# Grouped index loads, split row transfers and streamed TensorE passes in a two-layer graph kernel

**Profiler page.** How to read it: one execution, slowest core, us unless ns; L and a number is a source line. 1 busy time by engine, 2 the same in 40 slices (tenths; PEclk the granted TensorE clock), 3 DMA queues, 4 the chain that set the end, 5 groups by cost and what they waited for, 6 DMA issues and landing times. The chain is left out here.

```text
span 8937.1 us, 135501 instructions
## 1 busy us (share of the span) xinstructions
PE 6984.5 (78%) x34208; PEld 5262.4 (59%) x34209; DVE 3769.4 (42%) x6759; ACT 4052.3 (45%) x8652; POOL 4637.4 (52%) x4907
## 2 busy tenths in 40 slices
PE   6777777777777777777777887878787877887877
PEld 4556565565565655665565555655555555655556
DVE  4334444343343443444344444444444444444444
ACT  4444444444444444444434444444444444444443
POOL 4555555555555555555435555555555555555554
PEclk8888888888888888888868888888888888888888
DMA  3222221121221221222111111111111111111111
GB/s 84 42 41 43 43 44 41 42 43 42 43 42 41 43 43 41 43 43 45 40 31 33 34 33 32 34 34 35 32 35 34 33 33 33 34 34 34 34 32 33
DMA packets 602848, 348.15 MB, mean 39 GB/s; under 512 B 292053, under 2 KB 560428, under 8 KB 602558
## 3 DMA queue, kind: packets, MB, share of 16 engines
q0 software_dynamic: 156000, 162.10, 9.9%
q1 hardware_dynamic: 446596, 185.61, 8.8%
q10 hardware_dynamic: 218, 0.05, 0.0%
HBM read 338.84 MB, written 8.39 MB: 39 GB/s over the span
## 5 line engine op out<-in xcount | busy, mean ns | idle before, releaser
L790 PE MATMUL bank<-part_high,owner_hot 125*128 125x512 f32 (+1 forms) x9625 | 4319.4, 454 | 367.1 <-issue 263.7
L790 PE MATMUL bank<-part_low,owner_hot 125*128 125x512 f32 (+1 forms) x9625 | 3850.8, 414 | 179.6 <-issue 173.2
L777 POOL DMA_INDIRECT gathered<-projected_rows,index x2500 | 2367.2, 947 | 2140.7 <-DMA index<-in_src_cols 885.8
L777 POOL DMA_INDIRECT gathered<-hidden_rows,index x2375 | 2245.7, 946 | 1976.3 <-DMA index<-in_src_cols 1034.5
L790 PEld LDWEIGHTS bank<-part_high,owner_hot 125*128 125x128 f32 x9625 | 2067.6, 215 | 1027.5 <-issue 511.9
L790 PEld LDWEIGHTS bank<-part_low,owner_hot 125*128 125x128 f32 x9625 | 2062.1, 214 | 792.2 <-issue 434.2
L878 ACT ACTIVATE owner_hot<-owner_in,minus_piece 125x256 fp32r<-125x256 f32 (+2 forms) x5250 | 2080.2, 477 | 29.0 <-DMA owner_in<-owner_rows 19.5
L995 DVE SCALAR_TENSOR_TENSOR placed_rows<-window_f,places,bank 128x512 f32<-128x512 f32 x1375 | 1022.4, 744 | 2018.1 <-remote 850.1
L903 ACT ACTIVATE message<-gathered 128x384 f32<-128x384 f32 (+1 forms) x1250 | 530.8, 425 | 2332.1 <-DVE gathered L1031 1842.3
L810 PE MATMUL bank<-w_edge,edge_r 128*128 128x480 f32 x1250 | 790.4, 720 | 1003.3 <-ACT edge_r L890 678.6
L1037 DVE TENSOR_TENSOR sums<-sums,bank 97x64 f32 (+1 forms) x1250 | 266.5, 213 | 2912.7 <-remote 2338.9
(11 more groups left out here) (104 smaller groups left out, 774.9 us busy)
## 6 DMA issues: line engine op xcount, KB each, us to landing
edge_r<-in_edge SPq DMA_DIRECT2D x625, 80.0 KB
owner_in<-owner_rows SPq DMA_DIRECT2D x375, 128.0 KB
gathered<-projected_rows,index POOLq DMA_INDIRECT x2500
gathered<-hidden_rows,index POOLq DMA_INDIRECT x2375
edge_r<-in_edge SPq DMA_DIRECT2D x625, 40.0 KB
owner_in<-owner_rows SPq DMA_DIRECT2D x125, 192.0 KB
index<-in_src_cols SPq DMA_DIRECT2D x1250, 2.5 KB
owner_in<-owner_rows SPq DMA_DIRECT2D x250, 64.0 KB
```

The source lines that it names most:

```text
L777: pool.indirect_dma_start(gathered_rows(k, row)[:, t, :], None, table, bass.IndirectOffsetOnAxis(ap=index[k][:, t:t + 1], axis=0)).then_in ...
L790: last = nc.tensor.matmul(bank[pick_home[n]][:, 0:(b.stop - b.start) * D], pick_hot(n, j), part[0:NP, b, :].rearrange("p b f -> p (b f)"), ...
```

**Old kernel.**

| what | value |
|---|---|
| median time | 8921.69 us |
| profiled execution, own time / span | 8938.87 / 8937.1 us |
| TensorE busy | 6984.5 us (78%) |
| GpSimd busy | 4637.4 us (52%) |
| ScalarE busy / VectorE busy | 4052.3 / 3769.4 us |
| mean granted TensorE clock | 0.857 |
| DMA packets, under 512 B | 602848, 292053 |
| waits of gathers (L777) for the index DMA | 1920.4 us |

**Task.**

```python
h = jnp.maximum(_layernorm(x), 0.0)
# layer 0: m = relu(concat(h[src], edge16) @ w1a + b1a) @ w1b + b1b; mean over dst;
#          x = x + relu(concat(h, mean) @ w2a + b2a) @ w2b + b2b
h = jnp.maximum(_layernorm(x), 0.0)
# layer 1: m = relu(h[src] + edge32); x = x + (1 + eps) * h + segment_sum(m, dst)
```

**Patch.** Five things. The index loads of slots 0 to 2 and of 3 and 4 become one DMA each, sent when the last slot of its group is added. Row transfers of 125 partitions are split into 112 and 13. TensorE gets extra products (`stream_passes`, results unused) after layer 0's last scatter, in the node update and around the final transposes. The second normalisation's steps end at blocks 20, 40, 60, 80, 92, 100 in place of every 20. `finish` moves into the last edge block, and the far-window check of layer 1 moves ahead of its near windows. The core of the diff:

```diff
+INDEX_SLOTS = ((0, 1, 2), (3, 4))
+    DRAIN_PASSES, BATCH_PASSES = 24, 2
+    LATE_ENDS = (20, 40, 60, 80, 92, 100)
+    SPLIT_ROWS = (slice(0, 112), slice(112, NP))
-        index = [sb(f"index{k}", [P, TILES], I32) for k in range(SLOTS)]
+        index_group = [sb(f"index{g}", [P, len(slots), TILES], I32) for g, slots in enumerate(INDEX_SLOTS)]
+        index = [index_group[g][:, n, :] for g, slots in enumerate(INDEX_SLOTS) for n in range(len(slots))]
+        def move_rows(engine, to, of, done):
+            for rows in SPLIT_ROWS:
+                engine.dma_start(to(rows), of(rows)).then_inc(done, 16)
...
-                            sp.wait_ge(added, SLOTS * i + (k + SLOTS + 1))
+                            if layer or k in [slots[-1] for slots in INDEX_SLOTS]:
+                                sp.wait_ge(added, SLOTS * i + (k + SLOTS + 1))
                             if layer:
                                 load_edges(k, i + 1)
-                            sp.dma_start(index[k][:, :],
-                                         src_cols[:, bass.ds(SLOTS * i + (k + SLOTS), 1), :].rearrange(
-                                             "p o t -> p (o t)")).then_inc(index_in[layer][k], 16)
+                            for g, slots in enumerate(INDEX_SLOTS):
+                                if k == slots[-1]:
+                                    sp.dma_start(index_group[g][:, :, :],
+                                                 src_cols[:, bass.ds(SLOTS * i + (slots[0] + SLOTS), len(slots)), :]
+                                                 ).then_inc(index_in[layer][g], 16)
...
-                            pool.wait_ge(index_in[layer][k], 16 * i + 16)
+                            for g, slots in enumerate(INDEX_SLOTS):
+                                if k == slots[0]:
+                                    pool.wait_ge(index_in[layer][g], 16 * i + 16)
...
+                    if layer == 0:
+                        stream_passes(pick_home[0], DRAIN_PASSES)
+                    else:
+                        stream_passes(OUT_BANKS, BATCH_PASSES)
+                        pe.wait_ge(summed, SLOTS * ITERS + SLOTS)
+                        for q in range(OUT_BATCHES):
+                            if q >= OUT_BANKS:
+                                pe.wait_ge(joined, q - OUT_BANKS + 1)
+                            for j in range(OUT_BATCH):
+                                last = nc.tensor.transpose(bank[q % OUT_BANKS][0:NP, j * D:(j + 1) * D],
+                                                           sums[0:D, q * OUT_BATCH + j:N:BLOCKS], ident[0:D, 0:D])
+                            last.then_inc(turned, 1)
+                            if q + 1 < OUT_BATCHES:
+                                stream_passes(OUT_BANKS, BATCH_PASSES)
...
+        def stream_passes(home, passes):
+            for _ in range(passes):
+                nc.tensor.matmul(bank[home][:, 0:PIECE * D],
+                                 part_high[0:NP, 0:GROUP, :].rearrange("p b f -> p (b f)"),
+                                 part_high[0:NP, 0:PIECE, :].rearrange("p b f -> p (b f)"), start=True, stop=True)
...
                         if q + AHEAD < BATCHES:
                             mean(q + AHEAD)
+                            stream_passes(OUTPUT + 2, BATCH_PASSES)
...
         with ExitStack() as scope:
+            sum_far_windows(1)
             sum_near_windows(1, scope)
-            sum_far_windows(1)
-        finish()
```

More of the change, by code:

```diff
@@ L86, in gnn_kernel @@
     OUT_BATCHES = BLOCKS // OUT_BATCH
+    OUT_BANKS = 7
+    DRAIN_PASSES, BATCH_PASSES = 24, 2
+    LATE_ENDS = (20, 40, 60, 80, 92, 100)
     PLACES = ITERS * PICK_ROWS
     WIDES = 3
+    SPLIT_ROWS = (slice(0, 112), slice(112, NP))
+    assert ITERS == NP
     assert NP * BLOCKS == N and ITERS * SLOTS == CHUNKS and LN_BLOCKS * LN_STEPS == BLOCKS
@@ L93, in gnn_kernel @@
     assert PIECE * D <= PSUM_COLS and EDGE_ROWS < PICK_ROW
-    assert LN_BLOCKS // BATCH >= 3 and PAIRS * NP <= PSUM_COLS and OUT_BATCH * OUT_BATCHES == BLOCKS
+    assert all(end % BATCH == 0 for end in LATE_ENDS) and LATE_ENDS[-1] == BLOCKS and PAIRS * NP <= PSUM_COLS and OUT_BATCH * OUT_BATCHES == BLOCKS
     projected_rows = nc.dram_tensor("projected_rows", [N, H1], F32, kind="Internal").ap()
@@ L163, in gnn_kernel @@
         bank = [ctx.enter_context(nc.psum_tensor(f"bank{k}", [P, PSUM_COLS], F32)) for k in range(8)]
-        index_in = [[sem(f"index_in{layer}_{k}") for k in range(SLOTS)] for layer in range(2)]
+        index_in = [[sem(f"index_in{layer}_{g}") for g in range(len(INDEX_SLOTS))] for layer in range(2)]
+        gathers_in = [[sem(f"gather_in{layer}_{k}") for k in range(SLOTS)] for layer in range(2)]
         bounds_in = sem("bounds_in")
@@ L234, in split_semaphores, with centre @@
             return {name: sem(f"{name}{layer}") for name in ("masked", "high_copied", "split")}
-        def centre(dve, step, s):
-            b = ln_blocks(step)
+        def centre(dve, step, s, blocks_of=ln_blocks):
+            b = blocks_of(step)
             mean, total = stats[0:NP, 0, b], stats[0:NP, 1, b]
@@ L246, in centre, with add_squares, scale @@
                                     ALU.subtract).then_inc(s["centred"], 1)
-        def add_squares(dve, squares, step, s):
+        def add_squares(dve, squares, step, s, blocks_of=ln_blocks):
             dve.wait_ge(s["squared"], step + 1)
-            nc.vector.tensor_reduce(stats[0:NP, 1, ln_blocks(step)], squares[0:NP, :, :], AX.X,
+            b = blocks_of(step)
+            nc.vector.tensor_reduce(stats[0:NP, 1, b], squares[0:NP, 0:b.stop - b.start, :], AX.X,
                                     ALU.add).then_inc(s["spreads"], 1)
-        def scale(dve, step, s):
-            b = ln_blocks(step)
+        def scale(dve, step, s, blocks_of=ln_blocks):
+            b = blocks_of(step)
             inverse_root = stats[0:NP, 3, b]
@@ L264, in scale, with square, root @@
                                            op1=ALU.mult).then_inc(s["normed"], 1)
-        def square(act, squares, step, s):
+        def square(act, squares, step, s, blocks_of=ln_blocks):
             act.wait_ge(s["centred"], step + 1)
-            nc.scalar.activation(squares[0:NP, :, :], hidden[0:NP, ln_blocks(step), :], ACT.Square
+            b = blocks_of(step)
+            nc.scalar.activation(squares[0:NP, 0:b.stop - b.start, :], hidden[0:NP, b, :], ACT.Square
                                  ).then_inc(s["squared"], 1)
-        def root(act, step, s):
-            b = ln_blocks(step)
+        def root(act, step, s, blocks_of=ln_blocks):
+            b = blocks_of(step)
             act.wait_ge(s["spreads"], step + 1)
@@ L309, in load_first_indices @@
         def load_first_indices(sp, layer):
-            for k in range(SLOTS):
-                sp.dma_start(index[k][:, :], src_cols[:, k, :]).then_inc(index_in[layer][k], 16)
+            for g, slots in enumerate(INDEX_SLOTS):
+                sp.dma_start(index_group[g][:, :, :], src_cols[:, slots[0]:slots[-1] + 1, :]
+                             ).then_inc(index_in[layer][g], 16)
         def groups_of(step):
@@ L378, in load_nodes @@
                     def load_nodes(step):
-                        sp.dma_start(nodes[0:NP, ln_blocks(step), :], x_view[:, ln_blocks(step), :]
-                                     ).then_inc(x_in[step], 16)
+                        move_rows(sp, lambda rows: nodes[rows, ln_blocks(step), :],
+                                  lambda rows: x_view[rows, ln_blocks(step), :], x_in[step])
                     for step in range(LEAD + 1):
@@ L399, in _ @@
                         sp.wait_ge(done, count)
-                        sp.dma_start(projected_view[:, g * GROUP:(g + 1) * GROUP, :],
-                                     projected[0:NP, g % ROW_SLOTS, :, :]).then_inc(rows_out[g % ROW_SLOTS], 16)
+                        move_rows(sp, lambda rows: projected_view[rows, g * GROUP:(g + 1) * GROUP, :],
+                                  lambda rows: projected[rows, g % ROW_SLOTS, :, :], rows_out[g % ROW_SLOTS])
                         if g % STEP_GROUPS == 2:
                             k = g // STEP_GROUPS
-                            sp.dma_start(by_iter[0:ITERS, k, :], dst_rows[:, k, :]).then_inc(rows_in, 16)
+                            move_rows(sp, lambda rows: by_iter[rows, k, :], lambda rows: dst_rows[rows, k, :], rows_in)
                         if g == TURN_CODES_AFTER + 1:
                             sp.wait_ge(codes_copied, 2)
-                            sp.dma_start(owner_rows, owner_in[0:ITERS, :, :]).then_inc(owners_out, 16)
+                            move_rows(sp, lambda rows: owner_rows[rows, :, :], lambda rows: owner_in[rows, :, :],
+                                      owners_out)
                     for k in range(ROW_SLOTS):
-                        sp.wait_ge(rows_out[k], 16 * ((GROUPS - k + ROW_SLOTS - 1) // ROW_SLOTS))
-                    for k in range(SLOTS):
```

(70 more changed lines are left out.)

16 lines of the change are left out of this document (11 added, 5 removed).

**Predicted.** The edge loops, about 98% of the span, were to stay unchanged, with gains only at three ends: -19, -12, -4, +4, -7 and -1 sum to -39 us, from 8922 to 8883, put at 8885 us, range 8855 to 8922.

**Outcome.** The kernel now needs 15.5% more time.

The changed kernel takes 10319.39 us (median of 10 runs, 10289.8 to 10337.67); the kernel before, on the same chip, 8925.89 us. The ratio is 1.1546, 95% interval 1.1523 to 1.157: 15% slower, far outside my range of 8855 to 8922.

The account below looks back on a forecast made before the run.

Parts of the forecast that it names:

- The grouping of the index loads: In the two edge loops: later indices still leave gathers ahead of their adds; 0 us, give or take 15.
- The preparation: Before the edge loops: stores of 125 rows split as 112 and 13 spread over more DMA engines; about -19 us.
- The node update: Between the layers: streamed passes hold TensorE's clock near 1.00, VectorE then bounds each of 25 batches; -12 us.
- The 24 passes: Streamed TensorE passes before the phase change from layer 0 to the node update; a cost of +4 us.
- The end: Final 100 transposes: 23.10 us falls to 11.5 at twice the clock, plus 4.3 for 18 passes; -7 us.
- The small terms: Smaller last norm step and its store -4 us, 24 passes before the phase change +4, dropped barrier -1.
- the smaller last norm step: End of the second normalisation, before layer 1: the smaller step and its store save 4 us.
- the barrier: At the end of the kernel: dropping it saves 1 us.
- The way to the other side that I named: Node update and end: passes don't hold the clock up, some 30 us added, 8928 us; slower 0.09, within 0.2% 0.15.
- 62 passes: In the way to the other side: streamed passes besides the 24, at 0.43 us each if the clock stays low.

**Why the prediction was wrong.**

**The grouping of the index loads, forecast at 0 us.** This step failed, and it decided the outcome. I had reasoned that gathers run almost a lap ahead, that later indices would leave 15 to 20 us of slack before the rows are used, and that the wait for indices was therefore free. The slack was real: in the changed kernel VectorE's adds of gathered rows never waited for them. What failed is the silent step behind it, that a gather costs the other engines nothing whenever it is issued. The grouping lets GpSimd issue 12 and 8 or 7 gathers back to back, in layer 1 all 19 of a lap as one run, and late in such a run TensorE, and VectorE and ScalarE behind it, nearly stop: TensorE idles 11.0 us of each lap of layer 1 from the ninth gather on, against 3.1 us in the kernel before, and the lap grows from 33.7 to 40.8 us. This lengthening of the gather runs is the cause of the 15%; 885 of the 1333 us by which the profiled spans differ lie in layer 1 and 434 in layer 0, where a lap went from 36.1 to 39.5 us. The grouping alone, put into the kernel before, took 10313 us against 8937; single loads with their gathers held back to form the same runs took 10365 us; grouped loads with the gathers paced took 8778 us. The wait of GpSimd for its indices, which I had read as harmless slack, was what kept its runs short.

The clue was in the trace before. VectorE's adds of windows waited 2339 us on "remote", in stretches of up to 13 us (waits view), and TensorE's scatter products came 1.40 us apart for no reason that the profile shows (timeline, at the end of a run of 12 gathers from 7033.71 to 7047.45).

```profile
DVE sums L1037 <- remote: 2338.9, 399, 13.2
...
7047.17 0.22 PE L819 MATMUL bank<-onehot,message 128*32 128x64 f32 x1 [1.18 <-issue]
...
7048.58 0.22 PE L819 MATMUL bank<-onehot,message 128*32 128x64 f32 x1 [1.19 <-issue]
...
7049.98 0.27 PE L819 MATMUL bank<-onehot,message 128*32 128x64 f32 x1 [1.18 <-issue]
```

I asked whether VectorE waited for gathered rows, found that it didn't, and did not ask what it did wait for.

**The preparation, forecast at about -19 us.** Right in size and reason: the first gather starts at 59.7 us in place of 78.7, and from one of VectorE's norm steps to the next it takes 6.9 us (22.74 to 29.64 us) in place of 10.2 (24.77 to 34.92). Splitting 125 rows into 112 and 13 lifts the busy share of the DMA engines from a flat three tenths at 125 GB/s to three to seven tenths with up to 262 GB/s while the projected rows are stored.

The Trainium skill, in "DMA: Bandwidth & Descriptors", section "Why a DMA increments its semaphore by 16 and not by 1", says that a transfer is dealt to the largest number of engines, at most 16, that divides the outer dimension of both its sides. By that rule 125 rows go to 5 of 16 engines and 112 rows to all 16. The trace agrees: three tenths before (5/16 is 0.31), up to seven with the split.

**The node update, forecast at -12 us with the clock near 1.00.** Wrong: the streamed passes did not hold the clock. The first to last mean product took 91.6 us in place of 71.9, with TensorE busy 10.0 of 10.0 us in every window of 10 us and granted 0.50 in each from 5010 us on.

A batch takes 3.93 us in place of 2.97 (from the timeline); the two passes, about 1 us, are the difference. The 24 passes at the end of layer 0 ran right up to the update (4994.35 to 5000.07 us, first mean product at 5001.24), and the granted clock was 0.62 on average to 5010 us and 0.50 from there, with TensorE busy 8.7 of those 9 us.

**The end, forecast at -7 us.** Wrong for the same reason: the granted clock falls to 0.52 on average with the first passes and transposes (10232 to 10240 us) and is 0.50 from there, and first to last transpose takes 34.3 us in place of 22.7. Ten transposes take 2.4 us, near the 2.31 of before, and each two passes between them 1.15 us more.

**The small terms.** From the last mean product to the first gather of layer 1, where the smaller last norm step should give 4 us, it gave 1 (20.1 us in place of 21.3). No run isolates the 24 passes, forecast to cost 4 us, or the barrier, forecast to save 1. From the last gather of layer 0 to the first mean product it took 20.1 us before, 18.2 in the changed kernel and 22.2 with single index loads; from the last gather of layer 1 to the first transpose 20.4, 23.3 and 13.8 us.

**The way to the other side that I named** (passes that don't lift the clock) did happen, at about the size given: 20 us in the update and 12 at the end, of which the preparation paid back 19. (The forecast counted 62 passes outside the 24; the change has 64, as two more run ahead of the first transpose.) It is not what made the kernel slow: the whole change with single index loads took 8968 us, ratio 1.0038. I had priced the right risk at the ends and none at all in the 98% of the span where the loss lay. The median of that kernel lies 32 us above the kernel before (8937 us). Where these 32 us lie is open: its profiled execution was its fastest (8928 us), and there the stages outside the laps add up to 5 us more than before and the laps to 16 us less.

**What stays open** is why engines issue slowly late in a run of gathers. It is shown that they do; in 600 us of layer 1 of the changed kernel TensorE's first issue gap over 0.3 us comes 7.4 to 7.6 us into each run, and the last one 3.2 to 3.3 us after its end. The records do not say what they wait for.

Neither a count of gathers nor a time sets the start. In runs of 11 and 12 of the kernel before, the first gap comes 9.9 us into the run (median, 1.7 to 12.0). With GpSimd pausing ahead of slots 2 and 4 it comes 15.6 to 17.0 us into the runs of 12, after their last gather; there TensorE had stood idle, waiting for ScalarE's `owner_hot`, through nearly all of the first three gathers. Nor does the number of products that TensorE had started by then: 43 or 44 in the changed kernel, 49 to 51 with the pauses, but 10 to 61 in the kernel before. The Trainium skill, in "Runtime: NRT & Kernel Launch", section "Instruction fetch mechanics", says that each sequencer fetches its next page of instructions by a DMA queue of its own while it executes the present one, and that a taken branch out of the fetched pages must wait for a fetch. Fetches delayed behind the gathers' traffic would look like the stalls, but no run here shows it: the instruction queues record 14 and 21 packets in the whole span, 13 and 21 in the kernel before.

**What to carry to other kernels.**

A wait that costs nothing on its own engine may be what spaces that engine's traffic; before removing it, look at what the others do while the engine works without a break. Where GpSimd gathers with many small indirect DMAs, try spreading them between the steps of their consumer rather than letting them run as early as possible: here the changed kernel with one more wait per slot on VectorE's adds took 8778 us, against 10319 without that wait and 8937 before the change. And when several engines show idle time that nothing in the profile explains, line it up in time with what the remaining engine is doing.

**What the hardware showed that I had not expected.**

- TensorE executed products of one accumulation 2.8 us apart, against 0.23 us, late in an unbroken run of gathers spaced 1.25 us, with the DMA engines 5 to 35% busy and the clock still granted at 1.00.
- In the 600 us of layer 1 that I counted, TensorE was idle 83% of the time from the ninth gather of a run on (11.0 of 13.2 us a lap) and 9% before it (0.9 of 10.2 us).
- In the node update TensorE was busy 10.0 of 10.0 us, two streamed passes among the small products of every 3.9 us, and was granted 0.50 from 5010 us to the end of the update at 5092 us.
- Two kernels with runs of 12 gathers in layer 1 differed: 3.1 us of TensorE idle time a lap from the ninth gather on in the kernel before, whose runs are of 11 and 12, and 0.1 us where GpSimd paused between the runs.
- A GpSimd fill of 384 numbers on one partition took 0.41 us, and 0.15 us passed before the next one that waits for it.
